# Attention of a graph network: weights times counts by pairs of steps, a later use of the weights, and other ring sizes

**Trace summary.** The page is one execution under the profiler, slowest core; times in us unless marked ns, Lnnn a source line. Parts: engine busy times, 40 slices in busy tenths (PEclk is TensorE's granted clock), DMA queues, the critical chain, the costliest instruction groups (busy, mean ns, idle before and its releaser), DMA issues. The chain is left out here.

```text
span 3882.1 us, 42837 instructions
## 1 busy us (share of the span) xinstructions
PE 2622.3 (68%) x11790; PEld 1342.8 (35%) x11793; DVE 2356.9 (61%) x3786; ACT 1871.3 (48%) x2480; POOL 882.5 (23%) x948
## 2 busy tenths in 40 slices
PE   5777567643333333333378999999948899989995
PEld 3333367433333333333342333332317233333331
DVE  6888574401111111111149999999973899999996
ACT  2666523310000000000028889898942888989894
POOL 0000000057777777777700000000000000000000
PEclk9988799865555555555559999999977999999997
DMA  1343300261111111111100221203030022120200
GB/s 41 104 118 102 96 1 1 80 218 24 24 24 24 24 24 23 24 24 24 24 27 5 63 58 42 79 22 99 1 109 13 5 58 63 37 84 15 77 1 18
DMA packets 158766, 184.33 MB, mean 47 GB/s; under 512 B 30658, under 2 KB 111618, under 8 KB 158596
## 3 DMA queue, kind: packets, MB, share of 16 engines
q1 hardware_dynamic: 131980, 154.98, 13.4%
q0 software_dynamic: 26624, 27.32, 3.7%
HBM read 125.58 MB, written 56.64 MB: 47 GB/s over the span
## 5 line engine op out<-in xcount | busy, mean ns | idle before, releaser
L1435 PE MATMUL psum<-counts 128*65 128x270 f32 (+1 forms) x3200 | 1227.9, 506 | 80.2 <-DVE counts L1626 61.5
L1071 POOL DMA_INDIRECT counts<-relation_table,counts x832 | 842.0, 1012 | 285.8 <-issue 243.9
L1185 PE MATMUL psum<-counts 128*128 128x64 f32 x1664 | 408.5, 427 | 734.7 <-DMA counts<-relation_table,counts 733.0
L1626 DVE SCALAR_TENSOR_TENSOR counts<-counts 128x782 f32<-128x782 f32 x800 | 774.5, 968 | 95.5 <-ACT counts L1514 95.1
L1596 DVE SCALAR_TENSOR_TENSOR counts<-counts,a_level 128x782 f32<-128x782 f32 x768 | 790.2, 1029 | 14.8 <-DMA counts<-counts_table 4.9
L1514 ACT ACTIVATE counts<-psum,a_src 128x782 f32<-128x782 f32 x800 | 721.0, 901 | 134.0 <-PE psum L1424 133.3
L1107 DVE TENSOR_TENSOR counts<-iota,item_lists 128x512 f32<-128x512 f32 x208 | 143.8, 692 | 1031.3 <-PE psum L1185 1026.4
L1507 ACT ACTIVATE psum<-counts,a_src 128x782 f32<-128x782 f32 x800 | 732.4, 916 | 24.4
L1185 PEld LDWEIGHTS psum<-counts 128*128 128x128 f32 x1664 | 370.4, 328 | 773.4 <-issue 773.4
L1435 PEld LDWEIGHTS psum<-counts 128*65 128x65 f32 x3200 | 376.3, 137 | 749.6 <-issue 560.6
L732 ACT ACTIVATE stat<-stat,eps 128x25 f32<-128x25 f32 (+1 forms) x6 | 1.9, 317 | 1254.7 <-DVE stat L722 1254.7
(11 more groups left out here) (281 smaller groups left out, 1628.2 us busy)
## 6 DMA issues: line engine op xcount, KB each, us to landing
counts<-counts_table SPq DMA_DIRECT2D x200, 391.0 KB, 3.8
counts_table<-count_staging SPq DMA_DIRECT2D x25, 1600.0 KB, 7.1
counts<-relation_table,counts POOLq DMA_INDIRECT x832, 2.5
relation_table<-r_made SPq DMA_DIRECT2D x25, 512.0 KB, 2.6
counts<-a_dst_rows SPq DMA_DIRECT2D x32, 391.0 KB, 3.6
stored_lists<-counts SPq DMA_DIRECT2D x1, 832.0 KB
item_lists<-stored_lists SPq DMA_DIRECT2D x1, 832.0 KB
x_nodes<-in_x SPq DMA_DIRECT2D x1, 800.0 KB, 4.5
```

The costliest lines, as they stand in the source:

```text
L1071: nc.gpsimd.indirect_dma_start(out=rows[:, slot, u, :], out_offset=None, in_=table, in_offset=bass.IndirectOffsetOnAxis(ap=staged[:, half, ...
L1185: nc.tensor.matmul(core.psum[:, bass.ds(blocks[u] * D, D)], hots[:, slot, u, :], rows[:, slot, u, :], start=False, stop=True, skip_group_c ...
L1435: last = nc.tensor.matmul(sums_psum[:, lo:hi], att.values[:, j, u % HEADS, :], att.expd[:, n % WEIGHT_RING, lo:hi], start=(j == 0), stop=( ...
L1626: nc.vector.scalar_tensor_tensor(expd, expd, HUGE, att.slices[:, g % SLICE_RING, :], ALU.min, ALU.mult).then_inc(weighted, 1)
```

**Timings so far.**

| quantity | value |
|---|---|
| median of 3 runs | 3883.13 us (3880.0 to 3923.09) |
| the profiled execution's own time | 3883.86 us |
| its span in the trace | 3882.1 us |
| TensorE busy over the span | 2622.3 us (68%) |
| VectorE busy | 2356.9 us (61%) |
| ScalarE busy | 1871.3 us (48%) |
| stretch 2400 to 2600 us (attention, first layer): TensorE, VectorE, ScalarE busy | 185.13, 192.61, 178.13 of 200 us |

**Reference program.**

```python
def gat_conv(x, src, dst, n, W, att_src, att_dst, bias, concat):
    xp = (x @ W).reshape(n, H, C)
    a_s = (xp * att_src).sum(-1)
    a_d = (xp * att_dst).sum(-1)
    e = jax.nn.leaky_relu(a_s[src] + a_d[dst], 0.2)
    m = jax.ops.segment_max(e, dst, num_segments=n)
    ex = jnp.exp(e - m[dst])
    denom = jax.ops.segment_sum(ex, dst, num_segments=n)
    alpha = ex / (denom[dst] + 1e-16)
    msg = xp[src] * alpha[:, :, None]
    out = jax.ops.segment_sum(msg, dst, num_segments=n)
    out = out.reshape(n, H * C) if concat else out.mean(1)
    return out + bias
...
h = gat_conv(x, src, dst, n, W0, att_src0, att_dst0, bias0, True)
h = jax.nn.relu(layer_norm(h, ln0_g, ln0_b))
h2 = gat_conv(h, src, dst, n, W1, att_src1, att_dst1, bias1, False)
h2 = jax.nn.relu(layer_norm(h2, ln1_g, ln1_b))
```

**Change tried.** Weights are multiplied by counts for two steps in one VectorE instruction (the 25th step of a unit alone), unless the two slices lie on either side of the ring's end, where two instructions do it. The semaphore `weighted` counts these pairs, for TensorE and for the refill of the slices alike. TensorE uses a weight four steps after its step instead of two; the ring of weights has six slots instead of four, with an empty place at the end of each unit so that a pair is always adjacent; the ring of broadcast rows has two instead of three, and `summed` gets memory of its own. `RAISED_UPTO` is as before.

```diff
-SLICE_RING, SLICE_SEMS, WEIGHT_RING, ROW_RING = 32, 8, 4, 3
+SLICE_RING, SLICE_SEMS, WEIGHT_RING, ROW_RING = 32, 8, 6, 2
...
+LAG = 4
+
+def weight_slot(n):
+    u, j = divmod(n, STEPS)
+    return (u * (STEPS + 1) + j) % WEIGHT_RING
+
+def pairs_upto(n):
+    u, j = divmod(n, STEPS)
+    return u * (STEPS + 1) // 2 + j // 2 + 1
+
+def before_in_slot(n):
+    return max((m for m in range(max(0, n - 2 * WEIGHT_RING), n) if weight_slot(m) == weight_slot(n)), default=None)
...
                         if g < 2 * CHUNKS_OF_DST * STEPS:
-                            sp.wait_ge(weighted, u * STEPS + j + 1)
+                            sp.wait_ge(weighted, pairs_upto(u * STEPS + j))
                             slice_dma(core, att.slices, sp, g)
...
-                pe.wait_ge(weighted, n + 1)
+                pe.wait_ge(weighted, pairs_upto(n))
...
-                                            att.expd[:, n % WEIGHT_RING, lo:hi],
+                                            att.expd[:, weight_slot(n), lo:hi],
...
-                if n >= 2:
-                    add_values(n - 2)
+                if n >= LAG:
+                    add_values(n - LAG)
...
-                if n >= WEIGHT_RING:
-                    act.wait_ge(added, n - WEIGHT_RING + 1)
-                nc.scalar.activation(att.expd[:, n % WEIGHT_RING, :], logits_psum(n), ACT.Exp,
+                if before_in_slot(n) is not None:
+                    act.wait_ge(added, before_in_slot(n) + 1)
+                nc.scalar.activation(att.expd[:, weight_slot(n), :], logits_psum(n), ACT.Exp,
...
-                if j == 1 and u:
+                if j == LAG - 1 and u:
                     keep_sums(u - 1)
...
             def weigh(n):
...
-                expd = att.expd[:, n % WEIGHT_RING, :]
-                nc.vector.scalar_tensor_tensor(expd, expd, HUGE, att.slices[:, g % SLICE_RING, :],
-                                               ALU.min, ALU.mult).then_inc(weighted, 1)
+                slots, slices = slice(weight_slot(n) - j % 2, weight_slot(n) + 1), slice(g % SLICE_RING - j % 2,
+                                                                                         g % SLICE_RING + 1)
+                if j % 2 and g % SLICE_RING == 0:
+                    first, last = att.expd[:, slots.start, :], att.expd[:, slots.start + 1, :]
+                    nc.vector.scalar_tensor_tensor(first, first, HUGE, att.slices[:, SLICE_RING - 1, :],
+                                                   ALU.min, ALU.mult)
+                    nc.vector.scalar_tensor_tensor(last, last, HUGE, att.slices[:, 0, :], ALU.min, ALU.mult)\
+                      .then_inc(weighted, 1)
+                else:
+                    expd = att.expd[:, slots, :]
+                    nc.vector.scalar_tensor_tensor(expd, expd, HUGE, att.slices[:, slices, :], ALU.min, ALU.mult)\
+                      .then_inc(weighted, 1)
...
-                weigh(n)
+                if j % 2 or j == STEPS - 1:
+                    weigh(n)
                 for m in range(RAISED_UPTO[n - 1] if n else STEPS, RAISED_UPTO[n]):
                     raise_highest(m)
```

More of the change, by code:

```diff
@@ L1194 @@
 COUNTS_FREE = SLICE_RING * CHUNK * 4
-PER_UNIT = (([P, WEIGHT_RING, CHUNK], F32), ([P, ROW_RING, CHUNK], F32), ([P, WIDE], F32))
+PER_UNIT = (([P, WEIGHT_RING, CHUNK], F32), ([P, ROW_RING, CHUNK], F32))
 HIGHEST_AT = COUNTS_FREE + 8 * PADDED
@@ L1233, in __init__ @@
         self.turned = core.carve(COUNTS_FREE, ([P, 2, PADDED], F32))[0]
-        self.expd, self.dst_rows, self.summed = core.carve(COUNTS_FREE, *PER_UNIT)
+        self.expd, self.dst_rows = core.carve(COUNTS_FREE, *PER_UNIT)
+        self.summed = sb("a_summed", [P, WIDE], F32)
         self.highest, self.values = core.carve(HIGHEST_AT, *PER_LAYER)
@@ L1237, in __init__ @@
         self.work = core.carve(WORK_AT, ([P, DST_BLOCKS, HD], F32))[0]
-        assert 4 * (CHUNK * (WEIGHT_RING + ROW_RING) + WIDE) <= 8 * PADDED
+        assert 4 * CHUNK * (WEIGHT_RING + ROW_RING) <= 8 * PADDED
         self.a_src, self.level, self.a_src8, self.a_src2 = (sb(f"a_{n}", [P, BLOCKS, HEADS], F32)
@@ L1483, in _ @@
                     add_shifts(n + 1)
-            add_values(total - 2)
-            add_values(total - 1)
+            for n in range(total - LAG, total):
+                add_values(n)
             turn_sums(UNITS - 1)
```

**Effect.** Run time went up by 5.0%.

The changed kernel takes 4079.43 us (median of 10 runs) against 3884.67 us on the same chip: a ratio of 1.0495, 95% interval 1.0455 to 1.0534. It is slower by about 195 us. The forecast was 3990 us, range 3930 to 4050: the direction holds, the time lies above the range.

The account below looks back on a forecast made before the run. The prediction took VectorE to bound the attention stage. To 3883 us it added 162 us of waits for slices and took off 55 us saved by pairs, giving 3990 us, range 3930 to 4050.

Parts of the forecast that it names:

- 54 waits of 3.0 us, 162 us: Refilled units, last head of a chunk: VectorE stands 3.0 us at nine even slots in each of six units, adding 162 us.
- The saving that did not come: VectorE's weighing in attention: about 336 of 384 pairs each save 0.169 us, about 57 us, taken as 55 us.
- a fixed part of 168 ns in each operation: VectorE's operations: 692 ns for 512 elements and 968 for 782 give about 168 ns fixed, removed by each pair.
- a few steps of drain per layer: TensorE's later use of weights in attention: claimed to cost only a few steps per layer, with no time given.

**Why the prediction was right in direction and too low by 89 us.**

Times of a unit, the 25 steps of one head in one chunk, show where the time went. Six units, in the last head of a chunk, are refilled: slices that were used up are replaced there, and the maxima of the next unit are raised from the new ones. Of the others, 22 are ordinary, and the last of each of the two layers has no raises.

**The main cause, seen in advance.** The forecast said that the pairs release an even slice slot one step later, so that only one raise lies between the release and the read, and VectorE stands for the DMA: 54 waits of 3.0 us, 162 us. The trace of the changed kernel shows exactly 54 waits, of 2.6 us, 139.8 us in all against 4.9 us before; the refilled units grew from 52.68 to 74.87 us. Reading the refilled slices one step later, with the pairs left as they are, brought these units to 52.79 us and the kernel from 1.0495 to 1.018 of the time before. This is the main cause of the slowdown, 133 of the 190 us that the units grew by. The term was a fifth too large. It took the landing of 3.7 us and 0.3 us more from the release to the read; with the raise between, about 3.5 us passed (an estimate from the mean wait of 2.59 us and the 0.94 us by which a raise delays the next start). The landing from issue stayed at 3.7 us, and why the read came that much sooner stays open.

**The saving that did not come.** The forecast took 55 us off for the pairs, from a fixed part of 168 ns in each operation. This step failed, and two things were wrong in it.

- The 168 ns came from durations, and durations overlap. In the trace before, a raise starts 0.88 us after the weighing in front of it, although that lasts 0.97, and after, a pair occupies 1.70 us of VectorE's time against 2 x 0.88 = 1.76. A pair thus saves about 0.07 us, and 336 of them 24 us, not 57. The Trainium skill, in "Vector Engine (DVE) Microarchitecture Reference", section 5.2, Measured stream behaviour on trn2, states 1.0417 ns for a column and about 75 ns for an instruction after queue overlap; an estimate from that page is 0.89 us for 782 columns and 1.70 us for 1564, and the trace agrees with both (0.88 and 1.70).
- The pairs change what stands next to what. Before, weighings and raises alternated, and each overlapped with the next. Now two raises follow each other, and the second waits for the first and reads what it wrote: it starts 1.14 us after it instead of 0.95. That is 0.19 us lost where 0.07 was won, so two steps take 3.78 us instead of 3.66. In a trial that kept the pairs but wrote every other raise to a tile that is never read, so that neighbours did not depend on each other (the maximum is then over half of the blocks), two steps took 3.58 us.

**What was left out.** The forecast gave the later use of the weights "a few steps of drain per layer". This step failed too: it did not ask what else stands in TensorE's queue at a fixed step. The transposes of the maxima kept their place, one step after the last raise, while TensorE ran two steps further ahead of VectorE. TensorE waited there 116.2 us in all instead of 44.9, with the next shift behind it, ScalarE waited for the shift, and VectorE, which now needs two exponentials at once, waited 2.59 us in one unit of the trace where at the same place a single weighing had waited 0.93. Moving the transposes two steps later put the ordinary units back from 53.05 to 50.39 us, what they took before, and the kernel at 1.0295 of the time before. That it is the very same time is partly chance: the pairs' rows stay 12 x 0.12 = 1.4 us a unit slower (an estimate), and the wait that the kernel before had is gone as well. With the pairs undone, the later use and the new rings cost 0.66 us in an ordinary unit and 0.5% in all. So of the 2.66 us the slower rows and the later use alone explain some 2.1 us; that the rest comes from both together is an estimate, not tried apart.

**The sum.** Forecast: +162 for the slices, -55 for the pairs, +107 us. Shown: +133 us in the refilled units, +59 us in the ordinary ones, -2 us in the last units of the layers; the remaining 5 us lie outside these units. The oversized first term hid 29 us of the miss: with it right, the forecast would have been low by 118 us. With slices read one step later and transposes two steps later, the kernel with pairs took 3875.37 us, as before (ratio 0.9999); with the raises made independent as well, 3819.67 us (ratio 0.9825, 0.9746 to 0.9905). That this is near the 55 us of the forecast is chance: between these two runs it came with raises that overlap again, in a kernel whose maximum is over half of the blocks, and not from the 168 ns.

**What to carry to other kernels.**

When operations are merged, list everything that was released by the first of them and is now released by the second, and compare the new distance to its reader with the latency that it hides. Here 4.0 us of operations by their durations, some 3.6 us by their starts (an estimate: 4 of them take 3.66 us from start to start, and neighbours overlap by 0.09), nearly hid a landing of 3.7 us (15 waits, 4.9 us in all); one raise, about 1 us, did not. A lag or ring that changes in an in-order queue moves every other entry of that queue against the engines it waits for, so each constant that says "so many steps later" has to be looked at again. Price an operation by the distance of starts in a row of its kind, and look at who its new neighbours are: here an independent neighbour started 0.94 us later and a dependent one 1.14 us.

**What the runs showed of the hardware.**

Two VectorE operations of 782 columns in a row start 0.94 us apart when they are independent and 1.14 us apart when the second waits for the first and reads its output, at the same duration of 1.03 us. The Trainium skill, "VectorE: DVE Perf Modes", section The DRAIN you can't avoid, reports the same time for eight copies with a semaphore after each as with one after the last only, and says that "the semaphore costs nothing extra here". The trace agrees as far as signalling goes: the independent raises, 0.94 us apart, signal after each operation too. What costs 0.2 us is to wait for the operation just in front and read its output; the runs do not tell the wait from the dependence, as both were taken away together.

TensorE's granted clock was 1.00 in the windows of the kernel before and 0.92 to 0.94 in the same windows after. In the ordinary unit that holds the wait of 3.20 us for the maxima, it was 1.00 up to the end of that wait at 2427.3 us, 0.64 on average from there to 2432.0 us, and 1.00 again after: it fell from 2.4 to 1.2 GHz for a part of that stretch. In one refilled unit, with its waits for slices, it was 0.88 on average. The median transpose of the maxima took 421 ns instead of 273 ns. With either kind of wait taken away alone the clock in the window from 2400 to 2600 us was 0.96 and 0.97. How much of the 2.66 us of an ordinary unit is the clock and how much the wait itself was not tried apart.
